# A cross-network kernel: four of seven first-layer chunks in three rounded passes, and a prologue with finer signals

**Profiler page.** One profiled execution on the slowest core, in us unless ns is written; L12 is line 12 of the kernel. 1 busy time (PEld: TensorE's weight loads), 2 busy tenths in 40 slices (PEclk: granted clock), 3 DMA queues, 4 the chain that ended last, 5 costly groups with the idle time before them and its releaser, 6 DMA issues. The chain is left out here.

```text
span 1332.8 us, 20391 instructions
## 1 busy us (share of the span) xinstructions
PE 1286.1 (96%) x5584; PEld 972.5 (73%) x5584; DVE 1018.5 (76%) x759; ACT 1016.3 (76%) x3666; POOL 694.3 (52%) x715
## 2 busy tenths in 40 slices
PE   4789999999999999999999999999999999999988
PEld 4467777777787777877777777877778777777777
DVE  1367887788868888688877888678887888778991
ACT  1468887788877888688877888788886888688961
POOL 7468755466546556275554656366563756421200
PEclk9899999999999999999999999999999999999999
DMA  6423331222221221222211222222222222110100
GB/s 179 144 69 74 90 91 28 60 68 69 68 67 21 56 68 61 66 68 68 66 19 52 68 68 68 67 40 47 58 68 59 68 68 68 36 32 1 55 1 1
DMA packets 161835, 80.90 MB, mean 61 GB/s; under 512 B 139706, under 2 KB 146080, under 8 KB 161504
## 3 DMA queue, kind: packets, MB, share of 16 engines
q1 hardware_dynamic: 151316, 77.15, 22.1%
q0 software_dynamic: 10288, 2.74, 2.3%
q10 hardware_dynamic: 156, 0.24, 0.1%
HBM read 71.89 MB, written 8.20 MB: 60 GB/s over the span
## 5 line engine op out<-in xcount | busy, mean ns | idle before, releaser
L461 ACT ACTIVATE scaled<-ring,x0r 128x128 f32<-128x128 f32 x3456 | 965.0, 436 | 242.7 <-PE ring L731 213.8
L609 DVE TENSOR_REDUCE x<-scaled 128x64 f32<-128x2560 f32 x256 | 719.0, 2809 | 0.1
L727 PE MATMUL ring<-W1h,x1h 128*128 128x512 f32 (+1 forms) x1280 | 618.9, 484 | 20.1 <-DVE scaled L592 13.3
L731 PE MATMUL ring<-W1h,x1l 128*128 128x512 f32 (+1 forms) x1280 | 499.6, 390 | 0.0
L728 PE MATMUL ring<-W1l,x1h 128*128 128x512 f32 (+1 forms) x1280 | 498.4, 389 | 0.0
L592 DVE TENSOR_TENSOR scaled<-ring,x0r 128x512 f32<-128x512 f32 x384 | 262.1, 688 | 254.2 <-PE ring L731 247.5
L337 POOL DMA_INDIRECT emb<-in_tables,idx x320 | 311.7, 974 | 81.5 <-issue 74.1
L727 PEld LDWEIGHTS ring<-W1h,x1h 128*128 128x128 f32 x1280 | 241.9, 189 | 120.9 <-issue 48.2
L361 POOL TENSOR_TENSOR spread<-x0r,mask 128x320 f32<-128x320 f32 x128 | 94.6, 739 | 418.3 <-PE gram_ps L740 418.3
L728 PEld LDWEIGHTS ring<-W1l,x1h 128*128 128x128 f32 x1280 | 242.7, 190 | 86.8 <-issue 49.1
L349 POOL TENSOR_TENSOR shifted<-shifted 117x512 f32<-117x512 f32 (+1 forms) x217 | 276.7, 1298 | 43.8 <-DMA shifted<-rows 42.4
(11 more groups left out here) (66 smaller groups left out, 220.4 us busy)
## 6 DMA issues: line engine op xcount, KB each, us to landing
shifted<-rows SPq DMA_DIRECT2D x64, 468.0 KB
shifted<-rows SPq DMA_DIRECT2D x32, 702.0 KB
shifted<-rows SPq DMA_DIRECT2D x93, 78.0 KB
rows<-emb SPq DMA_DIRECT2D x96, 72.0 KB
emb<-in_tables,idx POOLq DMA_INDIRECT x320, 2.4
W<-in_w SPq DMA_DIRECT2D x2, 2496.0 KB, 12.5
WT_raw<-in_wt SPq DMA_DIRECT2D x1, 768.0 KB, 4.4
rows<-emb SPq DMA_DIRECT2D x32, 18.0 KB
```

What stands on the lines that cost most here:

```text
L461: last = nc.scalar.activation(scaled[:, i % 2, pair, :, j2], ring[u % RING][:, (f - a) * CROSS:(f - a + 1) * CROSS], ACT.Copy, scale=x0r[: ...
L609: nc.vector.tensor_reduce(x2[:, i % X2_RING, cols], scaled[:, i % 2, :, cols, :].rearrange("p q m j -> p m q j"), AX.XY, ALU.add).then_inc ...
L727: nc.tensor.matmul(dst, x1h[:, g % 2, c], W1h[:, w], start=True, stop=False)
L731: nc.tensor.matmul(dst, x1l[:, g % 2, c], W1h[:, w], start=False, stop=True).then_inc(unit_made, 1)
```

**Timings so far.**

| | before |
|---|---|
| time, median of 3 | 1336.4 us |
| profiled execution: time, span | 1334.64 us, 1332.8 us |
| TensorE busy | 1286.1 us (96%) |
| VectorE, ScalarE busy | 1018.5, 1016.3 us (76% each) |
| GpSimd busy | 694.3 us (52%) |
| from 600 to 700 us: TensorE, VectorE, ScalarE, GpSimd busy | 99.18, 80.97, 80.70, 58.05 us |
| from 0 to 100 us, in three stretches: TensorE busy | 16.52, 25.14, 30.06 us |
| granted TensorE clock, mean | 0.993 of full speed |

**Computes.**

```python
e = jnp.stack([tbl_0[ids[:, 0]], ..., tbl_38[ids[:, 38]]], axis=1)   # (1024, 39, 16)
x0 = xk = e
for W in (f0, f1, f2):                                   # each to 128 outputs
    z = jnp.einsum('bfd,bgd->bfgd', x0, xk).reshape(b, f * g, d)
    cur = jnp.einsum('bpd,pm->bmd', z, W)
    outs.append(cur)
    xk = cur
z = jnp.sum(jnp.concatenate(outs, axis=1), axis=-1)
h = jnp.concatenate([z, dense_ctx], axis=1)
h = jnp.maximum(h @ W_top1 + b_top1, 0.0)
h = jnp.maximum(h @ W_top2 + b_top2, 0.0)
y = h @ W_top3
```

**Modification.** Chunks 0, 2, 4 and 6 of the first layer go to TensorE in three passes of rounded operands for all groups but the first. GpSimd splits their products into a high part (a copy) and a low part (a subtraction); the weights are split once. In the prologue the ids are loaded by SyncE, three groups are gathered ahead of the slots and not two, group 0 signals its loads in parts, W1's low part is made in ten parts, group 1 is turned in slot 2 and not in slot 0, the third layer's weights are loaded after group 3, and there are 168 keep_warm transposes. Tower buffers share room with others, and WT2 is loaded later.

```diff
-SHIFT_DMAS = PER_CHUNK + 3
+SHIFT_PARTS = ((0, 2), (2, 4), (4, CHUNKS))
+SHIFT_DMAS = PER_CHUNK + len(SHIFT_PARTS)
...
+SPLIT_EVERY = 2
+SPLIT = -(-CHUNKS // SPLIT_EVERY)
...
+def turn_x0r_at(g, first):
+    return (2, 5) if first and g == 1 else TURN_X0R_AT[g]
+
+
+def copy_x0r_at(g, first):
+    return (2, 6) if first and g == 1 else COPY_X0R_AT[g]
...
+        W0h = sb("W0h", [PAIR_ROWS, SPLIT, CROSS], F32R)
+        W0l = sb("W0l", [PAIR_ROWS, SPLIT, CROSS], F32R)
...
+        pairs_h = sb("pairs_h", [128, SPLIT, GROUP_COLS], F32R)
+        pairs_l = sb("pairs_l", [128, SPLIT, GROUP_COLS], F32R)
...
-        WT1d3 = sb("WT1d3", [DENSE3, HID1], F32R)
+        WT1d3 = pairs_h[0:DENSE3, 3, :]
...
-        WT1d3_raw = sb("WT1d3_raw", [DENSE3, HID1])
+        WT1d3_raw = W0[0:DENSE3, 0:HID1 // CROSS, :].rearrange("p k m -> p (k m)")
         WT1_raw = sb("WT1_raw", [128, 3, HID1])
-        WT2_raw = sb("WT2_raw", [128, 2, 2 * HID2])
-
-        S0h = sb("S0h", [128, 3, BATCH // 2], F32R)
-        S0l = sb("S0l", [128, 3, BATCH // 2], F32R)
-        Sh = (S0h[:], W1h[:, 0:3 * 512].rearrange("p (c n) -> p c n", c=3))
-        Sl = (S0l[:], W1l[:, 0:3 * 512].rearrange("p (c n) -> p c n", c=3))
+        WT2_raw = WT1_raw[:, 0:2, :]
+
+        S0h, S0l = pairs_h[:, 0:3, :], pairs_l[:, 0:3, :]
+        Sh = (S0h, W1h[:, 0:3 * 512].rearrange("p (c n) -> p c n", c=3))
+        Sl = (S0l, W1l[:, 0:3 * 512].rearrange("p (c n) -> p c n", c=3))
...
-            sp.dma_start(base[:], bases).then_inc(base_in, 16)
+            sp.dma_start(all_ids[:], ids).then_inc(idx_in, 16)
+            sp.dma_start(base[:], bases).then_inc(idx_in, 16)
...
                 if isinstance(n, int) and n == 0:
                     sp.wait_ge(w0_summed, 1)
+                    sp.wait_ge(stored, STORES * 16)
+                    for k, (a, b) in enumerate(SHIFT_PARTS):
+                        chunks_dma(sp, g, a, b, first_shifted_in[k])
+                    return
                 if not (isinstance(n, int) and n < 2):
                     sp.wait_ge(pairs_used, (n - 1) * CHUNKS)
                     sp.wait_ge(x0r_turned, n - 1)
                 sp.wait_ge(stored, (n + 1) * STORES * 16)
-                if not (isinstance(n, int) and n == 0):
-                    for i in range(PER_CHUNK):
-                        base_dma(sp, g, i)
-                for a, b in ((0, 2), (2, 4), (4, CHUNKS)):
-                    sp.dma_start(shifted[0:PAIR_ROWS, p, 1 + a:1 + b, :],
-                                 bass.AP(tensor=rows.tensor, offset=rows[g, a:a + 1, :].offset,
-                                         ap=[[GROUP_COLS, PAIR_ROWS], [GROUP_COLS, b - a], [1, GROUP_COLS]])
-                                 ).then_inc(shifted_in[p], 16)
+                for i in range(PER_CHUNK):
+                    base_dma(sp, g, i, shifted_in[g % 2])
+                for a, b in SHIFT_PARTS:
+                    chunks_dma(sp, g, a, b, shifted_in[g % 2])
...
-                    if first and g == 1:
-
-                        sp.wait_ge(w1_low, 1)
+                    if first and g == 3:
+
+                        sp.wait_ge(w1_low, UNITS)
                         sp.dma_start(W2[:], w2).then_inc(w1_in, 16)
...
+            sp.wait_ge(tower_low, 5)
+            sp.dma_start(WT2_raw, wt2).then_inc(tower2_in, 16)
...
-            def make_products(t, g, numbers):
-                n = t * GROUPS + g
-                for o in numbers:
-                    if isinstance(n, int) and n * CHUNKS + o < BY_VECTOR:
-                        continue
-                    if o == 0 or isinstance(n, int) and n * CHUNKS + o == BY_VECTOR:
-                        pool.wait_ge(*group_in(t, g))
-                    height = chunk_rows(o)
-                    pool.tensor_tensor(shifted[0:height, g % 2, o + 1, :], shifted[0:height, g % 2, 0, :],
-                                       shifted[0:height, g % 2, o + 1, :], ALU.mult).then_inc(products_made, 1)
+            def make_product(t, g, o):
+                n = t * GROUPS + g
+                height = chunk_rows(o)
+                if o == 0:
+                    pool.wait_ge(*group_in(t, g))
+                pool.tensor_tensor(shifted[0:height, g % 2, o + 1, :], shifted[0:height, g % 2, 0, :],
+                                   shifted[0:height, g % 2, o + 1, :], ALU.mult).then_inc(products_made, 1)
+
+            def pair_place_free(t, g, o):
+                n = t * GROUPS + g
+                pool.wait_ge(*product_made(n, o))
+                if not (isinstance(n, int) and n < 2):
+                    pool.wait_ge(pairs_used, (n - 1) * CHUNKS + o + 1)
+
+            def high_pair(g, o):
+                height, q = chunk_rows(o), o // SPLIT_EVERY
+                pool.tensor_copy(pairs_h[0:height, q, :], shifted[0:height, g % 2, o + 1, :]).then_inc(pairs_high, 1)
+
+            def low_pair(t, g, o):
+                n = t * GROUPS + g
+                height, q = chunk_rows(o), o // SPLIT_EVERY
+                pool.wait_ge(pairs_high, (n - 1) * SPLIT + q + 1)
+                pool.tensor_tensor(pairs_l[0:height, q, :], shifted[0:height, g % 2, o + 1, :],
+                                   pairs_h[0:height, q, :].bitcast(F32), ALU.subtract).then_inc(pairs_low, 1)
...
-            pool.dma_start(all_ids[:], ids).then_inc(idx_in, 16)
             pool.memset(x0r[:, :, :, FIELDS:FIELDS + 1], 1.0).then_inc(ones_set, 1)
             pool.memset(scaled[:, :, EMPTY_PLACE // 2, :, EMPTY_PLACE % 2], 0.0).then_inc(empty_set, 1)
-            pool.wait_ge(base_in, 16)
-            pool.wait_ge(idx_in, 16)
-            for g in range(GROUPS):
+            pool.wait_ge(idx_in, 32)
+            make_idx(0, 0)
+            emb_free(0, 0)
+            gather(0, range(TAKES))
+            for g in range(1, GROUPS):
                 make_idx(0, g)
-            for g in range(2):
+            for g in range(1, AHEAD):
                 emb_free(0, g)
                 gather(g, range(TAKES))
-            make_products(0, 1, range(CHUNKS))
+            for o in range(CHUNKS):
+                make_product(0, 1, o)
+                if o % SPLIT_EVERY == 0:
+                    pair_place_free(0, 1, o)
+                    high_pair(1, o)
+                    low_pair(0, 1, o)
...
-                    start = first and i < SLOTS_G
                     later = g + AHEAD + 1 < GROUPS or left
                     tl, gl = t + (g + AHEAD + 1) // GROUPS, (g + AHEAD + 1) % GROUPS
-                    if not start and (ahead < GROUPS or left):
-                        make_products(t + ahead // GROUPS, ahead % GROUPS, PRODUCTS_IN_PHASE[ahead_phase])
-                    if start and phase % 2 == 0:
-                        emb_free(0, 2 + phase // 2)
-                    elif coming and phase == 0:
+                    made = PRODUCTS_IN_PHASE[ahead_phase] if (ahead < GROUPS or left) and not (first and ahead < 2) else ()
+                    ta, ga = t + ahead // GROUPS, ahead % GROUPS
+                    for o in made[0:1]:
+                        make_product(ta, ga, o)
+                        pair_place_free(ta, ga, o)
+                    if coming and phase == 0:
                         emb_free(tc, gc)
                     if phase == 2 and later:
                         idx_free(tl, gl)
                     make_spread(t, i)
-                    if start:
-                        gather(2 + phase // 2, range(5 * (phase % 2), 5 * (phase % 2) + 5))
-                    elif coming:
+                    for o in made[0:1]:
+                        high_pair(ga, o)
+                    for o in made[1:2]:
+                        make_product(ta, ga, o)
+                    for o in made[0:1]:
+                        low_pair(ta, ga, o)
+                    if coming:
                         gather(gc, TAKES_IN_PHASE[phase])
                     if phase == 2 and later:
                         make_idx(tl, gl)
-                    if start and phase > 1:
-                        make_products(0, 2, PRODUCTS_IN_PHASE[ahead_phase])
...
+            act.wait_ge(w0_summed, 1)
+            nc.scalar.activation(W0h[:], W0[:, 0:CHUNKS:SPLIT_EVERY, :], ACT.Copy).then_inc(w0_high, 1)
...
-            nc.vector.tensor_tensor(W1l[:], W2[:].rearrange("p f m -> p (f m)"), W1h[:].bitcast(F32),
-                                    ALU.subtract).then_inc(w1_low, 1)
+            for u in range(UNITS):
+                a, b = unit_fields(u)
+                cols = slice(a * CROSS, b * CROSS)
+                nc.vector.tensor_tensor(W1l[:, cols], W2[:, a:b, :].rearrange("p f m -> p (f m)"),
+                                        W1h[:, cols].bitcast(F32), ALU.subtract).then_inc(w1_low, 1)
+
+            dve.wait_ge(w0_high, 1)
+            nc.vector.tensor_tensor(W0l[:], W0[:, 0:CHUNKS:SPLIT_EVERY, :], W0h[:].bitcast(F32), ALU.subtract
+                                    ).then_inc(w0_low, 1)
...
-                        dve.wait_ge(*group_in(0, g))
```

(86 more changed lines are left out.)

**Effect.** The kernel now needs 1.7% less time.

The changed kernel takes 1315.14 us (median of 4 runs, 1313.01 to 1316.93); beside it the kernel before took 1337.22 us. The ratio is 0.9834, with a 95% interval of 0.9816 to 0.9853: 22 us faster.

What follows compares the result with a forecast made beforehand. TensorE was taken to bound the kernel from about 60 us to the tail, if GpSimd can feed it. 1336.4 less 20 us (steady part) and 5 us (start) gives 1311.4, say 1312 us, range 1304 to 1322.

Steps and rivals of the forecast that it cites:

- The total: Whole kernel: 1336.4 - 20 - 5 = 1311.4, say 1312 us, range 1304 to 1322.
- 20 us in the steady part: TensorE's steady stream: 0.16 us saved for each of 4 chunks in 31 groups, 20 us in all.
- 5 us at the start: Prologue: slot 3 expected to start 3 to 8 us earlier, 5 us in the sum.
- Three passes for one fp32 product: First-layer chunk on TensorE: three rounded passes take 0.70 us, the full fp32 product 0.86 us, 0.16 us less.
- Times 124: Steady part: the 0.16 us is gained at all 124 split chunks, 20 us, as TensorE is busy 99.2 of 100 us.
- GpSimd keeps up in the steady part: GpSimd per group: about 24 us plus 9 us of subtractions and copies, 33 us, fit in 38 us with little slack.
- The feared bound of 41 us a group: Slower case: copies and subtractions nearer 2 us each, GpSimd becomes the bound, about 1360 us; chance of slower 0.05.
- the foreseen mechanism: Prologue: group 1's 6.0 us wait goes, but its splits delay the spread to near 68 us, wanted at about 58.
- units would start some 4 us earlier: Prologue: group 0's products begin when its first part lands, so units should start some 4 us earlier.

**Why the prediction was right, and what it had wrong inside.**

In what follows a group is 512 columns of the batch; it is worked in 4 slots, and its first layer has 7 chunks, of which chunks 0, 2, 4 and 6 are now split by GpSimd and taken by TensorE in three rounded passes. The second layer is worked in units, ten a slot, and each unit's result waits in a bank until VectorE or ScalarE has scaled it. A spread is an operand that GpSimd makes for each slot.

**The main cause.** The kernel got 22 us faster, and the larger part is the new prologue: with it alone, and nothing split, the kernel took 1319.0 us, 17.6 us under the 1336.6 us measured beside it. The splits alone, with the old prologue, took 1334.1 us, only 2.5 us faster, and on top of the new prologue they add about 4 us (1319.0 to 1315.1). They do save 13.2 us in the steady part (slot 8 to slot 124: 1117.3 to 1104.1 us with either prologue), but they cost most of that at the start, where TensorE has to wait for what GpSimd makes behind them.

What the new prologue removes is seen in its traces: TensorE's stops of 6.0 us for group 1's data and 3.9 us for group 2's first product, and the low clock behind both, by an estimate 4.3 us. That comes to 14.2 us, beside the 17.6 us measured. The rest wasn't traced, and of the single edits of the prologue (the order of the gathers, the finer signals, the later turn and load, the longer keep_warm) none was run by itself, so it is not shown what each gives.

**The total: right, in part by luck.** 1312 us was predicted, 1315.1 measured. The forecast sum was 20 us in the steady part and 5 us at the start; measured were 13.2 and 8.4 us by the two profiles. The terms were off by 7 and 3 us on opposite sides: the start gave more than was summed, for reasons that the prediction did not have, and covered half of what the steady part lacked.

**Three passes for one fp32 product: right per chunk.** The fp32 product takes 0.86 us by the distance of starts, three rounded passes take 0.70 us, measured after the change as well. The Trainium skill (FP8 and Floating Point Precision, TensorE Precision Notes) says that true FP32 takes four passes through the array. The trace comes close: 0.86 us is 3.7 of this kernel's rounded passes of 0.233 us; four would be 0.93 us.

**Times 124: the step that failed.** The prediction multiplied the 0.16 us with all split chunks, because TensorE was busy 99.2 of 100 us. Three of the four chunks of a group gave theirs, at 0.14 us. Chunk 0 gave nothing in three groups of four: from slots 6, 10 and 14 of a tile, the distance to the next slot's sum is 7.84 us before and after. There VectorE works without a gap (two sums of 2.81 us, the scalings, and 0.68 us each for the low part and the sum of the first layer's result), and TensorE, having done its unit, stood 0.73 us for the bank that VectorE frees last. With chunk 0 back in its longer form, which would have cost 4.6 us had it counted in all 29 groups, the kernel took 1313.6 us against 1315.1, the distance stayed 7.84 us and the wait shrank by just the 0.16 us. With VectorE's 0.68 us sum of the first layer's result left out, TensorE began that unit 0.50 us sooner and the kernel took 1302.3 us. So VectorE bounds that stretch, though it is busy only 81% on average. Three chunks give about 0.14 us each in 29 groups, 12 us, and chunk 0 about 1 us more from the one slot in a tile that the third layer makes long for TensorE: 13.2 us. Of the 6.8 us that the term was too large, chunk 0's 22 other places are 3.5 us, the 8 split chunks of the two groups ahead of slot 8, which the 13.2 us leave out, 1.3 us, and 0.14 in place of 0.16 us the rest; why a chunk gives 0.14 us wasn't traced.

**GpSimd keeps up in the steady part: right.** 9 us a group were forecast for the splits, with 1.0 us for a copy. A copy takes 0.61 us, a subtraction 1.29 us, so 7.6 us a group, and GpSimd ends at 70% busy. With the splits slots 8 to 124 took the same 1104.1 us with either prologue. The feared bound of 41 us a group did not come. Its price of about 1360 us was reckoned too low in any case: a group takes 38.5 us in the kernel before (1117.3 us for 29), so 31 groups at 41 us are some 77 us more than before, about 1410 us.

**The start: the foreseen mechanism right, a second one missed.** The prediction had the end of the 6.0 us stop for group 1, a landing near 50 us, a first spread near 68 us and a stop for it, and slot 3 earlier by 3 to 8 us. The trace has 50.3 us, 67.2 us, a stop of 4.8 us, and slot 3 earlier by 7.7 us. That units would start some 4 us earlier was wrong: TensorE's first unit begins at 42.35 us in place of 43.38. What was missed is the gather of group 2. In the kernel before, that gather stands behind group 1's products, and TensorE waited 3.9 us at 92.3 us for the group's first product. With the splits in front of it, and the old order, this wait grew to 14.8 us and slot 8 came 10.3 us late. The new prologue gathers group 2 before the products, and no such wait is left with it, with or without splits. The clock was missed as well: behind its two stops TensorE in the kernel before worked at half speed for a while, by an estimate 4.3 us, the changed kernel behind its one stop 1.7 us. Up to slot 3 the kernel before loses 3.9 us in the second stop, and 2.6 us more than the changed kernel to the clock; without these 6.5 us slot 3 would have been about 1 us earlier, not 5.

**What was given back.** With group 1 alone left unsplit the kernel took 1307.7 us, 7.5 us faster than the changed kernel: GpSimd's first spread came at 59.0 in place of 67.2 us, and slot 8 at 129.2 in place of 136.0 us. The stop of 4.8 us is gone, and so is the low clock behind it: the granted clock was 0.72 from 66 to 72 us in the changed kernel, 1.00 with group 1 unsplit, an estimated 1.7 us of work. The small rest wasn't traced.

**What to carry to other kernels.**

A bound engine's saving is to be multiplied by the places where it is bound, not by all places: look at each kind of slot in the timeline for who ends last, since an engine that is 81% busy on average can be full for 8 us where the saving stands. Work added to an engine with slack in the steady part is paid at the start, where that engine makes the first data. Leave the added work out for the first group that it holds up (7.5 us here), and put long-latency gathers ahead of it (here run only together with the rest of the new prologue). And count a stop of TensorE as longer than it is, for the low clock behind it.

**What the runs showed of the hardware that was not expected.**

GpSimd's copy of 117 x 512 fp32 values into the rounded type took 0.61 us, less than half of its 1.29 us for a product or a subtraction of the same size, where 1.0 us had been assumed. And a stop of 4.8 us on TensorE, which ended at 68.05 us, was followed by a granted clock of 0.50 from 68 to 70 us and 0.66 from 70 to 72, while the kernel without that stop kept 1.00. In the kernel before, a stop of 3.9 us was followed by 0.50 too, and there two passes began 0.42 us apart in place of 0.23.
